# TensorE's loop over pairs of tiles, the MLP in groups of two tiles, and v's projection inside probabilities times v

**Profiler page.** The page is one execution under the profiler, slowest core; times in us unless marked ns, Lnnn a source line. Parts: engine busy times, 40 slices in busy tenths (PEclk is TensorE's granted clock), DMA queues, the critical chain, the costliest instruction groups (busy, mean ns, idle before and its releaser), DMA issues. The chain is left out here.

```text
span 3800.6 us, 103513 instructions
## 1 busy us (share of the span) xinstructions
PE 2800.5 (74%) x40674; PEld 1874.4 (49%) x40675; DVE 2877.3 (76%) x5592; ACT 2886.6 (76%) x5582; POOL 763.7 (20%) x498
## 2 busy tenths in 40 slices
PE   5366666666665666758888888888788888889886
PEld 2144444444444444535555555555555555555553
DVE  5899989988998989866676666676676766767773
ACT  4899999999999999837677666667676766767673
POOL 0000000000000000033433333334333333333330
PEclk7565556665666566579999998999999999999998
DMA  0000000000000000022222222222222222222221
GB/s 24 4 7 7 7 7 7 7 7 7 7 7 7 7 7 7 1 66 59 52 69 63 54 57 65 53 52 59 63 59 50 69 56 55 55 65 61 52 58 35
DMA packets 93670, 138.61 MB, mean 36 GB/s; under 512 B 32497, under 2 KB 34545, under 8 KB 92785
## 3 DMA queue, kind: packets, MB, share of 16 engines
q1 hardware_dynamic: 93168, 131.76, 14.2%
HBM read 20.49 MB, written 1.05 MB: 6 GB/s over the span
## 5 line engine op out<-in xcount | busy, mean ns | idle before, releaser
L423 ACT ACTIVATE junk_act<-scores,points 128x1024 bf16<-128x1024 f32 x512 | 581.1, 1139 | 21.3 <-DVE points L500 21.3
L371 PE MATMUL ps<-q_stack,k_stack 72*128 72x128 bf16 x2048 | 410.8, 289 | 179.4 <-ACT exps_t_a L438 176.2
L358 PE MATMUL ps<-k_stack,q_stack 72*128 72x512 bf16 x512 | 232.6, 573 | 418.7 <-DMA k_stack<-k_parts 224.6
L1453 ACT ACTIVATE exps_b<-ps,less_max,rnorm_q_scaled 128x64 f32<-128x64 f32 x1536 | 465.6, 442 | 10.2 <-DVE less_max L1610 7.4
L1159 POOL TENSOR_TENSOR k_cos<-k_normed,rotary_scaled 128x1024 f32<-128x1024 f32 x96 | 226.2, 2356 | 1205.9 <-PE ps L1237 1138.3
L373 PE MATMUL ps<-minus_ident,drops 128*128 128x128 bf16 x2048 | 414.2, 290 | 0.0
L371 PEld LDWEIGHTS ps<-q_stack,k_stack 72*128 72x128 bf16 x2048 | 275.5, 136 | 256.6 <-issue 242.7
L1219 PE MATMUL ps<-w_qkv,x_tile 128*128 128x512 f32 x768 | 366.8, 601 | 23.6 <-DMA w_o<-b_wo 17.3
L1606 DVE TENSOR_REDUCE max_b<-ps 128x16 f32<-128x1024 f32 x96 | 117.3, 1221 | 320.6 <-PE ps L1262 286.8
L438 ACT ACTIVATE exps_t_a<-ps 128x512 f32<-128x512 f32 x512 | 282.3, 589 | 95.4 <-PE ps L373 95.4
L470 DVE TENSOR_SCALAR_CACHE_REDUCE scores<-ps 128x1024 f32<-128x1024 f32 x256 | 309.7, 1218 | 36.6 <-PE ps L358 35.9
(11 more groups left out here) (209 smaller groups left out, 6502.3 us busy)
## 6 DMA issues: line engine op xcount, KB each, us to landing
v_windows<-v_tok SPq DMA_DIRECT2D x1536, 64.0 KB
w_qkv<-b_wqkv SPq DMA_DIRECT2D x18, 512.0 KB, 3.8
q_stack<-q_parts SPq DMA_DIRECT2D x288, 16.0 KB
k_stack<-k_parts SPq DMA_DIRECT2D x288, 16.0 KB
w_o<-b_wo SPq DMA_DIRECT2D x6, 512.0 KB, 3.8
w<-b_w SPq DMA_DIRECT2D x6, 341.0 KB, 3.1
w<-b_w SPq DMA_DIRECT2D x6, 192.0 KB, 2.9
x<-x_t SPq DMA_DIRECT2D x1, 1024.0 KB, 4.8
```

What stands on the lines that cost most here:

```text
L358: mm = nc.tensor.matmul(ps[:, BANK * (2 * (j % 2) + h):BANK * (2 * (j % 2) + h + 1)], qs[:, n % SLOTS, P * j:P * (j + 1)], ks[:, n % SLOTS ...
L371: nc.tensor.matmul(out, ks[:, n % SLOTS, P * c:P * (c + 1)], qs[:, n % SLOTS, P * j:P * (j + 1)], start=True, stop=False)
L423: nc.scalar.activation(junk_a[:, j % 2, :], S[:, g, j, :], ACT.Sign, bias=at, accum_out=cnt[:, g, k, j:j + 1]).then_inc(s_ct, 1)
L1453: ins = nc.scalar.activation(pe_[:, h, :], ps[:, at:at + 2 * WIN], ACT.Exp, bias=less[:, h:h + 1], scale=rq[:, t % 2, h:h + 1])
```

**Timings so far.**

| | before |
|---|---|
| time, median of 3 runs | 3793.8 us (3786.78 to 3795.98) |
| profiled execution | 3802.37 us, span 3800.6 us |
| PE busy, whole span | 2800.5 us, 74% |
| DVE, ACT, POOL busy | 76%, 76%, 20% |
| stretch 2400 to 2750 us: PE, DVE, ACT busy | 296.39, 234.75, 234.04 of 350.00 us |
| the same stretch: granted TensorE clock, DMA share | 0.96, 0.23 |
| instruction queue q8, packets and MB | 335, 5.49 |

**Task.**

```python
def attn_layer(x, Wqkv, qs, ksc, Wo):              # 16 heads of 64
    q, k, v = jnp.split(x @ Wqkv, 3, -1)
    q, k, v = (sh(q), sh(k), sh(v))
    q = l2norm(q) * qs
    k = l2norm(k) * ksc
    q = q * cos * scale + rotate_half(q) * sin * scale
    k = k * cos * inv + rotate_half(k) * sin * inv
    out = local_attention(q, k, v)                 # windows of 32, each sees itself and the one before
    return out.transpose(0, 2, 1, 3).reshape(b, n, INNER) @ Wo

def ffn_layer(x, g, bln, W1, b1, W2, b2):
    xn = (x - mu) / jnp.sqrt(var + 1e-05) * g + bln
    a, gate = jnp.split(xn @ W1 + b1, 2, -1)
    return a * jax.nn.gelu(gate, approximate=False) @ W2 + b2

for i in range(DEPTH):                             # 6
    x = attn_layer(shift_tokens(x), ...) + x
    x = ffn_layer(shift_tokens(x), ...) + x
x = x + _L0_attn_ref(xn, ...) + _L0_ffn_ref(xn, ...)
```

**Modification.** PE no longer runs the shared loop over layers but a loop of its own over pairs of tiles; the other engines keep the layer loop. The MLP works on groups of two tiles (256 columns), with gate and up of a chunk side by side in one bank. `probs_v` and `project_v` are split in halves that alternate, and v's place in the ring moves ahead of q's and k's.

```diff
+        PAIR = 2
+        GROUP = PAIR * P
+        GROUPS_L = TILES // PAIR
+        GROUPS_B = GROUPS_L * DEPTH
...
-        side = ring(1)
+        side = (ring(1)[:, 0:GROUP], ring(1)[:, GROUP:2 * GROUP])
+
+        gate_bank = lambda c: ring(c)
...
-            in_period = ((CT_, n_ - 1), (PT_, n_), (TQ_, n_ + 1), (TK_, n_ + 1), (V_, n_ + 2))
+            in_period = ((CT_, n_ - 1), (PT_, n_), (V_, n_ + 2), (TQ_, n_ + 1), (TK_, n_ + 1))
...
                 def gate_up(m, c):
 
                     o, n_ = CH[c]
-                    if c:
-                        pe.wait_ge(s_ge, 3 * m + c)
-                    nc.tensor.matmul(ring(0)[0:n_, :], w1[:, DI + o:DI + o + n_], xl[:], start=True, stop=True).then_inc(s_g, 1)
-                    if c:
-                        pe.wait_ge(s_h, 3 * m + c)
-                    nc.tensor.matmul(ring(1)[0:n_, :], w1[:, o:o + n_], xl[:], start=True, stop=True).then_inc(s_a, 1)
+                    if c == 2:
+                        pe.wait_ge(s_h, 3 * m + 1)
+                        pe.sem_inc(M["passed"], 1)
+                    for i, at in enumerate((DI + o, o)):
+                        mm = nc.tensor.matmul(gate_bank(c)[0:n_, GROUP * i:GROUP * (i + 1)], w1[:, at:at + n_], xl[:],
+                                              start=True, stop=True)
+                    mm.then_inc(s_a, 1)
...
+                def pair(u):
+                    one, two, three = (u - behind if not isinstance(u, int) or 0 <= u - behind < GROUPS_B else None
+                                       for behind in (1, 2, 3))
+                    for d in range(PAIR):
+                        n = tile(u, d)
...
+                        if within(u, d):
+                            scores(u, d)
+                        if d == 0 and three is not None:
+                            pe.wait_ge(s_h, 3 * three + 3)
+                            pe.sem_inc(M["passed"], 1)
+                        if within(u, d - 1):
+                            turn_ctx(u, d - 1)
+                        if within(u, d + 3):
+                            project(u, d + 3, 0)
...
+                        if d == 0:
+                            if two is not None:
+                                variance(two)
+                            if three is not None:
+                                down(three)
+                        else:
+                            if one is not None:
+                                mean(one)
+                            if two is not None:
+                                rstd_by_token(two)
+                        if within(u, d - 1):
+                            project_out(u, d - 1)
...
+                        if within(u, d):
+                            turn_probs(u, d)
+                        for i in range(2):
+                            if within(u, d):
+                                probs_v(u, d, i)
+                            if within(u, d + 2):
+                                project_v(u, d + 2, i)
+                        if within(u, d + 1):
+                            turn_q(u, d + 1)
+                            turn_k(u, d + 1)
+                        if within(u, d + 3):
+                            project(u, d + 3, 1)
+                        if d == 1 and two is not None:
+                            pe.wait_ge(s_xn, two + 1)
...
+                            for c in range(3):
+                                gate_up(two, c)
+
+                prologue()
+                FIRST, LAST = 3, ALL // PAIR - 2
+                for u in range(FIRST):
+                    pair(u)
+                with pe.Fori(FIRST, LAST) as u:
+                    pair(u)
+                for u in range(LAST, GROUPS_B + 4):
+                    pair(u)
...
                 def period(l, t):
-                    j = t % 4
-                    m = group(l, t, 1 if j else 2)
...
                     if within(l, t + 3):
                         squares(l, t + 3, 0)
+                    if within(l, t + 2):
+                        v_out(l, t + 2)
                     if within(l, t + 1):
                         qk_out(l, t + 1)
-                    if within(l, t + 2):
-                        v_out(l, t + 2)
...
-                    if j == 3 and m is not None:
-                        gelu(m, 0)
-                        gelu(m, 1)
+                    if t % 2 == 1 and group(l, t, 2) is not None:
+                        for c in range(3):
+                            gelu(group(l, t, 2), c)
                 layers(act, prologue, period)
```

More of the change, by code:

```diff
@@ L930, in local_transformer @@
         mxb, sumb, rsum = (sb(n, [P, BH]) for n in ("max_b", "sum_b", "rsum_b"))
[L931 to L937, removed]
+        xs = sb("x_shifted", [P, GROUP])
+        xc = sb("x_centred", [P, GROUP])
+        xq = sb("x_square", [P, GROUP])
+        xl = sb("x_layer_normed", [P, GROUP])
+        dg = sb("rstd_diagonal", [P, PAIR, P])
+        gel = sb("gelu", [P, 3, GROUP])
+        hid = sb("hidden", [P, 3, GROUP])
         s_fix = sem("b_constants")
@@ L1023, in group @@
         def group(l, t, behind):
-            m = G * l + t // 4 - behind
-            if isinstance(l, int) and not 0 <= m < G * DEPTH:
+            m = GROUPS_L * l + t // PAIR - behind
+            if isinstance(l, int) and not 0 <= m < GROUPS_B:
                 return None
@@ L1030, in group_layer @@
         def group_layer(l, t, behind):
-            return l + (t // 4 - behind) // G
+            return l + (t // PAIR - behind) // GROUPS_L
         def group_at(t, behind):
-            g = (t // 4 - behind) % G
-            return g * BANK // T, g * BANK % T
+            g = (t // PAIR - behind) % GROUPS_L
+            return g * GROUP // T, g * GROUP % T
         def layers(eng, prologue, period):
@@ L1053, in _ @@
                 sp.dma_start(mask[:], A["b_mask"]).then_inc(s_fix, 16)
-                for s, k in ((s_v, 4), (s_qn, 2), (s_c, CREDIT), (s_yo, 1), (s_co, 1), (s_fo, G), (s_s, 2),
+                for s, k in ((s_v, 4), (s_qn, 2), (s_c, CREDIT), (s_yo, 1), (s_co, 1), (s_fo, GROUPS_L), (s_s, 2),
                              (s_f, 2), (s_pv, 2), (s_e, 2), (s_v2[0], V2_CREDIT), (s_v2[1], V2_CREDIT)):
@@ L1197, in period @@
                 def period(l, t):
-                    m = group(l, t, 1)
-                    if t % 4 == 3 and m is not None:
+                    m = group(l, t, 2)
+                    if t % 2 == 1 and m is not None:
                         layer_normed(l, t, m)
@@ L1206, in _, with ring_count, emptied, within @@
             def _(pe):
[L1207 to L1214, removed]
+                tile = lambda u, d: PAIR * u + d
+                def ring_count(table, step, what, u, d):
+                    if isinstance(u, int):
+                        return table[what, tile(u, d)]
+                    return table[what, TILES + d] - step * TILES + step * PAIR * u
+                def emptied(what, u, d, i):
+                    return ring_count(PLACE, 10, what, u, d) + i + 1 + CREDIT
+                def within(u, d):
+                    return not isinstance(u, int) or 0 <= tile(u, d) < ALL
+                def layer(u, d):
+                    return (tile(u, d)) // TILES
+                def free(what, u, d, i):
+                    pe.wait_ge(s_c, emptied(what, u, d, i) - 2)
+                def project(u, d, which):
+                    n, p = tile(u, d), d % 2
+                    if d % PAIR == 0:
+                        pe.wait_ge(s_wq[which], 16 * layer(u, d) + 16)
                         pe.sem_inc(M["passed"], 1)
@@ L1221, in project, with project_v, turn @@
                     mm.then_inc(s_q, 1)
-                def project_v(l, t):
-                    if t % TILES == 0:
-                        pe.wait_ge(s_wv, 16 * (l + t // TILES + 1))
+                def project_v(u, d, i):
+                    if d % PAIR == 0 and i == 0:
+                        pe.wait_ge(s_wv, 16 * layer(u, d) + 16)
                         pe.sem_inc(M["passed"], 1)
[L1227 to L1232, removed]
+                    free(V_, u, d, i)
+                    nc.tensor.matmul(ring(i), xst[:, d % 2, :], w_qkv[:, QK + BANK * i:QK + BANK * (i + 1)],
+                                     start=True, stop=True).then_inc(s_v, 1)
+                def turn(kind, u, d, src, halves=(0, 1)):
                     for i in halves:
-                        free(kind, l, t, i)
+                        free(kind, u, d, i)
                         for c in range(4):
@@ L1238, in turn, with turn_q, turn_k, turn_probs @@
                         mm.then_inc(s_f, 1)
-                def turn_q(l, t):
-                    pe.wait_ge(s_r, TILES * l + t + 1)
+                def turn_q(u, d):
+                    pe.wait_ge(s_r, tile(u, d) + 1)
                     pe.sem_inc(M["passed"], 1)
-                    turn(TQ_, l, t, lambda c: q_rot[:, t % 2, 2 * c:2 * c + 2, :])
-                def turn_k(l, t):
```

(188 more changed lines are left out.)

37 lines of the change are left out of this document (17 added, 20 removed).

**Outcome.** Slower: a run takes 3.1% more time than it did.

The changed kernel took 3911.53 us (median of 4 runs, 3907.14 to 3916.49) against 3793.56 us before: a ratio of 1.0314, 95% interval 1.0296 to 1.0333, 118 us more. The time is near the forecast, but the profile after shows other causes than the forecast named.

The account below looks back on a forecast made before the run. From 1,650 us on, PE, about 85% busy, was taken to bound the kernel. Jumps 203, v's projection -70 and table loads +15 gave +148 us, or +54 with one gap; the middle, about +106, gave 3,900 us, range 3,745 to 4,005.

Parts of the forecast that it names:

- Each jump of PE's loop costs 5.20 us: End of PE's two-tile loop body: 39 more jumps, gaps of 2.80 and 2.40 us each; 203 us, or 109 with one gap.
- the other side: PE's loop: short body kept or prefetched, jumps almost free, issue gaps gone; some 90 us faster, 3,705 us; chance of faster 0.24.
- v's projection in two parts: Between halves of probabilities times v on PE: removes half of 77.8 us issue idling and all other counted waits, about 70 us.
- Groups of two cost 15 us by their table loads: MLP on ACT: 48 more table loads of 1,283 ns, 62 us, mostly in idle time; 15 us on the path.
- The waits before the turned probabilities: PE's waits ahead of the turned probabilities: claimed to stay about as they are.
- The sum of +106 us: Whole kernel: about +106 us, taken as the middle between +148 us and +54 us, giving 3,900 us.
- its two sums: Whole kernel: +148 us if both gaps return at each jump, +54 us if only the first does.

**Why the prediction came out near the time, and was wrong in its reasons.**

The change is 118 us slower because v's projection, moved ahead of q's and k's turn, no longer separates k's turn from the next tile's scores. GpSimd starts to rotate k at k's turn and needs 7.2 us for it. DVE's less_max, whose two inputs are both in SBUF, now comes while GpSimd's last addition runs, and it stands until that addition ends: 2.21 us instead of 0.18 in an odd period, and over 1 us in 40 of the 90 records between 1700 and 3750 us. The exponentials start that much later, PE waits 3.70 us for them, and its next products run at the lower clock. With only GpSimd's addition held back until less_max is done, the kernel took 3795.9 us: 115.6 of the 118 us are gone, and less_max never took over 0.27 us. With v's projection alone put back the kernel took 3767.9 us, and with v's projection alone moved in the kernel before, 3896.6 us.

Step by step:

- **Each jump of PE's loop costs 5.20 us, 203 us in all.** This step failed, in size and in sign. The gaps at the end of the old loop's body were read from a body of 16 tiles; by the bytes fetched, the body of two tiles is kept. The instruction queue brought 1.75 MB instead of 5.49 MB, at the end of the round that was read PE has no gap, and with v at its old place and groups of two, the loop over pairs gained 84.7 us (3852.6 to 3767.9 us). The prediction's sentence for the other side, that PE keeps the short body, named this, and its 90 us lies near what the loop gained.
- **v's projection in two parts takes out about 70 us of waits.** The waits went as forecast: idle time before probabilities times v fell from 98.6 to 24.1 us, before v's products from 16.5 us to nothing (to 35.2 and 0.5 us with the move alone, so the short loop has a share in the first). But the move cost 143.6 us on top of the other two parts, and 102 us alone. The forecast asked what the projection fills at its new place and not what it had kept apart at its old one. Of the 143.6 us, 115.6 are the blocked less_max. The other 28 us are open. The order itself may be most of it: from the first window product of probabilities times v to the next projection of q and k PE takes 6.28 us with the parts alternating and 6.04 us without, 0.24 x 96 = 23 us. But that is read from one period of each timeline and was not run by itself, and v's products took 38.4 us more in all (227.1 against 188.7 us), part of it at the lower clock.
- **Groups of two cost 15 us by their table loads.** The size was off, and the cause was another. With Identity for Gelu, and so without any of these loads, the changed kernel took 3919.4 us, so there the loads cost nothing; without the stall of less_max this was not run. Groups of two alone cost 58 us (3852.6 against 3794.8 us in the same comparison). In the trace of that kernel PE waits 26.2 and 14.5 us for hidden, the MLP's gated values, at the turned context and the third gate, where it did not wait before, and 78.1 us for the exponentials instead of 41.6; these waits are 77 us more, but idle time on issue was less there (102.6 against 133.2 us over 1700 to 3900), and they were not taken away one by one. What makes up the 58 us is not shown.
- **The waits before the turned probabilities stay as they are.** They rose from 100.0 to 232.2 us. This is where the stall of less_max comes to light.
- **The sum of +106 us** was near +118 us by luck, because its errors cancelled: measured one on top of the other, the groups gave +58, the loop -85 and v's move +144, where the forecast had +15, +109 to +203 and -70. The middle of its two sums, +148 and +54 us, is +101 and not +106.

The parts do not simply add. With v split, the loop over layers put back took 3910.1 us, the same as with the loop over pairs; the idle time on issue that the short loop saves came back as waits for the exponentials and for DVE. Whoever had tested the loop only on top of v's move would have thrown away 85 us.

The Trainium skill, page "SBUF — State Buffer", section "Who interferes with whom", says that a DVE instruction with two SBUF inputs contends with a GpSimd instruction that reads SBUF, and that the order of issue decides which of them blocks. The trace agrees: GpSimd's addition began at 2477.89 us and less_max at 2478.05, and they ended at 2480.23 and 2480.26.

**What to carry to other kernels.**

Before work on PE is moved, look at what the other engines do in the gap that it filled: the finish of a GpSimd instruction can lie within about 0.1 us of the start of a DVE instruction that it would block, as it does here with v at its old place. A DVE instruction that takes over ten times its usual length (min 174, max 2,331 ns in one group) is the mark of it, and a wait on GpSimd's side, where there is slack, takes it away. When a loop is shortened, read the bytes of the instruction queue against the instructions run, and don't carry a jump's cost over from a longer body.

**What the runs showed of the hardware that was not expected.**

- By the bytes fetched, PE keeps a loop body of two tiles. By the source, with the two records that each float32 product of 128 rows shows, that is about 660 products and as many weight loads; and the queue brought 21 bytes per product or load run (1.75 MB over 82,405) instead of 67 (5.49 MB over 81,349). With PE's loop over layers alone put back it brought 5.59 MB.
- The 85 us that the short loop gained were visible before as idle time on issue, 126 us of it before PE's window products and turns (92.4 and 33.8), in gaps of up to 2.6 us. With v's projection at its old place and groups of two, all idle time on issue over 1700 to 3900 us is 102.6 us with the loop over layers and 13.2 us with the loop over pairs.
- The block goes the other way as well. Where GpSimd's addition was held back until less_max was done, it met DVE's q_rotated, also with two SBUF inputs, and took 3.30 us instead of 2.35; what that cost was not measured by itself.
- The Trainium skill, page "Runtime: NRT & Kernel Launch", section "Instruction fetch mechanics", gives PE room for 2,048 instructions and says that the stream is fetched ahead, mostly hidden. The room agrees with a body that is kept; that fetching is hidden does not, since the loop over layers took 85 us more, with 89 us more idle time on issue.
